# Reordering the tile step of a second attention layer, with its later stages one step sooner

### What is the reference?

```python
q = split(x @ Wq.T + bq)      # 16 heads of 8
k = split(x @ Wk.T + bk)
v = split(x @ Wv.T + bv)
q = _apply_rope(_rmsnorm(q, norm_w), cos, sin)
k = _apply_rope(_rmsnorm(k, norm_w), cos, sin)
scores = jnp.einsum('bqhd,bkhd->bhqk', q, k)
pattern = jnp.square(scores / D_HEAD) * causal
z = jnp.einsum('bhqk,bkhd->bqhd', pattern, v).reshape(B, S, D_MODEL)
return x + z @ Wo.T * SCALE
```

### What was edited?

The stage lists of TensorE and ScalarE are put in another order, and every stage from state, mixing and projection onward moves one step earlier; squares move from lead 0 to lead 1, the step of their scores, and the transposes of queries and keys from lead 1 to lead 2. VectorE keeps its order, with the later leads one higher; its variance buffer's index changes parity. The arithmetic is the same. The two lists before and after, and the rest:

```diff
@@ -501,7 +501,7 @@
                         sp.dma_start(xs[1][at(X1_SHARED + SEQ * i + P * t, P), 1:D + 1], xn2[:, slot(i, t), 1:D + 1])\
                             .then_inc(s(f"a1_nat{t % 4}"), 16)
                     stage(8, load_got)
-                    stage(-3, store)
+                    stage(-2, store)
                 stream(i, step)
             each_body(body)
 
@@ -608,7 +608,7 @@
                             g.indirect_dma_start(xs[1], bass.IndirectOffsetOnAxis(idx[:, slot(i, t), c:c + 1], 0),
                                                  xn2[:, slot(i, t), 0:XW], None).then_inc(s(f"a1_scat{t}"), 16)
 
-                    stage(0, causal)
+                    stage(1, causal)
                     stage(-2 * T, scatter_tile)
                 stream(i, step)
             each_body(body)
@@ -700,7 +700,7 @@
 
                         if not isinstance(i, int) or 0 <= T * i + r + 7 < TOKENS // P + 9:
                             need(a, s("a1_mv"), i, r + 8)
-                            need(a, s("a1_var2"), i, r - 1)
+                            need(a, s("a1_var2"), i, r)
                             a.activation(stds[:, (r + 1) % 2, :], moments[:, (r + 1) % 2, :, 1], ACT.Sqrt,
                                          bias=eps1[:, :]).then_inc(s("a1_std"), 1)
 
@@ -759,17 +759,17 @@
                         copy(keysT[:, :], banks[3][:, P:2 * P])
                         a.activation(feats[t % 4][:, 0, :], banks[3][:, 0:P], ACT.Square).then_inc(s("a1_qT"), 1)
 
-                    stage(0, squares)
+                    stage(5, copy_x1)
                     stage(4, root_heads)
-                    stage(1, copy_q)
-                    stage(5, copy_x1)
-                    stage(-4, copy_x2)
-                    stage(-1, copy_z)
                     stage(2, high)
+                    stage(1, features)
+                    stage(1, squares)
+                    stage(0, copy_z)
+                    stage(2, copy_q)
                     stage(5, copy_qkv)
-                    stage(-8, copy_sums)
-                    stage(1, features)
-                    stage(-4, copy_logits)
+                    stage(-7, copy_sums)
+                    stage(-3, copy_x2)
+                    stage(-3, copy_logits)
                     roots()
 
                 def copy_x2(i, t):
@@ -1187,7 +1187,7 @@
                         v.bn_stats(bn2[:, t % 2, :], row(i, t))
 
                     def moments2(i, t):
-                        v.bn_aggr(moments[:, (t + 1) % 2, 1, :], bn2[:, t % 2, :]).then_inc(s("a1_var2"), 1)
+                        v.bn_aggr(moments[:, t % 2, 1, :], bn2[:, t % 2, :]).then_inc(s("a1_var2"), 1)
 
 
                     stage(3, newton_heads(2))
@@ -1195,20 +1195,20 @@
                     stage(4, sum_squares)
                     inverse()
                     routes(stage, 0)
-                    stage(-2, add_attention)
+                    stage(-1, add_attention)
                     stage(7, add_expert(0))
                     v.drain()
                     stage(7, add_expert(1))
                     newton_both(0)
                     routes(stage, 1)
-                    stage(-2, stats2)
+                    stage(-1, stats2)
                     stage(2, product0a)
                     stage(3, scale_heads)
                     v.drain()
                     stage(7, stats1)
                     newton_both(1)
                     routes(stage, 2)
-                    stage(-2, moments2)
+                    stage(-1, moments2)
                     stage(2, product0b)
                     stage(4, inverse_heads)
                     stage(3, turn)
@@ -1221,9 +1221,9 @@
                     v.drain()
                     routes(stage, 4)
                     stage(4, newton_heads(1))
-                    stage(-1, new_state)
+                    stage(0, new_state)
                     stage(6, normalise1)
-                    stage(-3, normalise2)
+                    stage(-2, normalise2)
                     stage(2, products)
                     v.drain()
 
@@ -1231,7 +1231,7 @@
 
                     wait_earlier(v, s(f"a1_nat{t % 4}"), 16 * (2 * i + t // 4))
                     wait_earlier(v, s(f"a1_scat{t}"), 32 * (i - 1))
-                    v.tensor_scalar(xn2[:, slot(i, t), 1:D + 1], flat(X[:, at(T * i + t, 1), :]), moments[:, (t + 1) % 2, 1, 0:1],
+                    v.tensor_scalar(xn2[:, slot(i, t), 1:D + 1], flat(X[:, at(T * i + t, 1), :]), moments[:, t % 2, 1, 0:1],
                                     recs[:, 0, 1:2],
                                     ALU.subtract, ALU.mult).then_inc(s("a1_ln2"), 1)
 
@@ -1289,7 +1289,7 @@
 
                 def routes(stage, n):
 
-                    for first, lead in ((0, -5), (5, -6), (10, -7), (15, -9)):
+                    for first, lead in ((0, -4), (5, -5), (10, -6), (15, -8)):
                         stage(lead, route(first + n))
 
                 stream(i, step)
@@ -1549,7 +1549,7 @@
                     def qkv(i, t):
                         need(pe, s("a1_xT"), i, t + 1)
                         need(pe, s("a1_qv"), i, t)
-                        wait_earlier(pe, s("a1_scopy"), min((T * i + t - 13) // T, SEQS))
+                        wait_earlier(pe, s("a1_scopy"), min((T * i + t - 12) // T, SEQS))
                         biased(banks[4][:, 0:3 * D], x1T[:, t, :], WA[1][:, 0:3 * D], R_QKV1, 3 * D)\
                             .then_inc(s("a1_qkv"), 1)
 
@@ -1582,22 +1582,22 @@
                         pe.transpose(banks[3][:, 0:P], qk[:, t, 0:D], ident)
                         pe.transpose(banks[3][:, P:2 * P], qk[:, t, D:2 * D], ident).then_inc(s("a1_plain"), 1)
 
-                    stage(-2, project)
                     stage(5, flip_x1)
-                    stage(1, flip_q)
-                    stage(-4, flip_x2)
-                    stage(-1, add_state)
-                    stage(-1, mix)
-                    stage(-8, sums)
-                    stage(5, qkv)
-                    stage(-4, gates)
+                    stage(-1, project)
                     stage(1, shifts)
                     stage(1, scores)
+                    stage(0, add_state)
+                    stage(0, mix)
+                    stage(2, flip_q)
+                    stage(-7, sums)
+                    stage(5, qkv)
+                    stage(-3, flip_x2)
+                    stage(-3, gates)
 
                 def sums(i, t):
 
                     if t == T - 1:
-                        need(pe, s("a1_qv"), i, t + 13)
+                        need(pe, s("a1_qv"), i, t + 12)
                         routing_sums(banks[4], 3 * D, s("a1_mask2"), i, s("a1_sums"))
 
                 def flip_x2(i, t):
```

### What did one profiled run look like?

One profiled execution on the slowest core, in us unless ns is written; L12 is line 12 of the kernel. 1 busy time (PEld: TensorE's weight loads), 2 busy tenths in 40 slices (PEclk: granted clock), 3 DMA queues, 4 the chain that ended last, 5 costly groups with the idle time before them and its releaser, 6 DMA issues.

```text
span 1662.2 us, 40836 instructions
## 1 busy us (share of the span) xinstructions
PE 1360.0 (82%) x13792; PEld 1071.7 (64%) x13792; DVE 1020.1 (61%) x3824; ACT 734.2 (44%) x2207; POOL 707.0 (43%) x760
## 2 busy tenths in 40 slices
PE   4887885199999568888888887887858899999997
PEld 1555554188888435555555555555548899999997
DVE  5788786155555488788888878888642222222268
ACT  1222221022222256666667667667524344444443
POOL 1034546466666412223444434444462256555500
PEclk9898895599999769899999999999879899999999
DMA  4001111355556300011111111111036677777776
GB/s 136 1 27 32 39 35 42 106 152 162 163 159 164 84 7 17 22 24 32 37 37 36 37 31 42 35 37 29 22 122 181 185 218 232 219 222 225 216 199 174
DMA packets 151528, 163.63 MB, mean 98 GB/s; under 512 B 20019, under 2 KB 122299, under 8 KB 151378
## 3 DMA queue, kind: packets, MB, share of 16 engines
q1 hardware_dynamic: 133970, 127.79, 28.3%
q0 software_dynamic: 17408, 33.87, 5.9%
HBM read 116.96 MB, written 46.70 MB: 98 GB/s over the span
## 4 chain that ended last, share of the span: by engine, by line
PE 31%; issue 25%; POOL 17%; DVE 10%; ACT 9%; POOLq 4%; DVEq 3%; DMA 1%; SPq 0%
POOL ys L585 10%; ACT score L724 7%; PE bank L1312 6%; PE bank L1531 4%; PE bank L1525 4%; PE bank L1511 4%; PE bank L1561 3%; POOLq L199 3%; POOL xs L608 2%; POOL xs L573 2%; PE bank L1311 2%; PE bank L1306 1%; POOL word L202 1%; PE bank L1543 1%; DVE X L1060 1%
## 5 line engine op out<-in xcount | busy, mean ns | idle before, releaser
L1349 PE MATMUL bank<-XC,WT 128*128 128x256 f32 x1408 | 343.9, 388 | 13.8 <-DVE XC L1012 13.8
L585 POOL DMA_INDIRECT ys<-YT,spot x288 | 285.3, 990 | 91.8 <-issue 91.8
L600 POOL TENSOR_SCALAR_AFFINE_SELECT score<-score 128x2048 f32<-128x2048 f32 x64 | 139.8, 2184 | 379.8 <-ACT score L724 379.8
L1349 PEld LDWEIGHTS bank<-XC,WT 128*128 128x128 f32 x1408 | 258.8, 194 | 49.5 <-DVE XC L1012 20.3
L639 ACT ACTIVATE HT<-bank,WT 128x256 f32<-128x256 f32 x416 | 174.4, 470 | 236.1 <-PE bank L1349 233.4
L980 DVE TENSOR_TENSOR YT<-bank,BT 128x256 f32<-128x256 f32 x176 | 74.5, 423 | 301.2 <-DMA ys<-YT,spot 176.6
L1360 PEld LDWEIGHTS bank<-WT,HT 128*128 128x128 f32 x1664 | 202.5, 192 | 5.4
L573 POOL DMA_INDIRECT xs<-xn,idx x128 | 123.4, 964 | 188.6 <-DVE idx L360 150.0
L1360 PE MATMUL bank<-WT,HT 128*128 128x128 f32 x1664 | 202.8, 276 | 0.0
L637 ACT ACTIVATE SG<-bank,WT 128x256 f32<-128x256 f32 x144 | 60.4, 471 | 209.6 <-PE bank L1349 209.6
L608 POOL DMA_INDIRECT xs<-xn,idx x128 | 126.4, 988 | 47.2 <-issue 30.9
(11 more groups left out here) (222 smaller groups left out, 2647.6 us busy)
## 6 DMA issues: line engine op xcount, KB each, us to landing
WT<-w_exp SPq DMA_DIRECT2D x88, 514.5 KB, 3.8
XT<-xs SPq DMA_DIRECT2D x144, 130.0 KB, 2.8
WT<-w_exp SPq DMA_DIRECT2D x72, 258.5 KB, 2.8
got<-ys SPq DMA_DIRECT2D x64, 128.0 KB, 2.8
BT<-b_out SPq DMA_DIRECT2D x89, 64.0 KB, 4.0
ys<-YT,spot POOLq DMA_INDIRECT x288
X<-x_in SPq DMA_DIRECT2D x8, 512.0 KB, 4.2
xs<-xn,idx POOLq DMA_INDIRECT x256, 2.4
```

Of the source, the lines that this page charges most:

```text
L585: g.indirect_dma_start(ys[n], bass.IndirectOffsetOnAxis(spot[m][:, a_:a_ + 1], 0), YT[u][:, a_, :], None, bounds_check=2 * TOKENS - 1, oob ...
L600: g.affine_select(out=all_scores, in_=all_scores, compare_op=ALU.is_ge, fill=0.0, base=0, pattern=[[0, H], [1, P]], channel_multiplier=-1)\
L1349: last = pe.matmul(hp[:, c, :], WT[m][:, P * cc:P * (cc + 1)], XC[u], start=True, stop=True)
```

### How fast was the old version?

| what | value |
|---|---|
| median of three runs | 1668.37 us |
| profiled execution, its own time | 1663.98 us |
| its span | 1662.2 us |
| 800 to 1100 us: waits of TensorE (transpose, L1577) for ScalarE's squares (L724) | 50.7 us in 31 times |
| 800 to 1100 us: waits of ScalarE (zT) for the mixing product (L1531) | 36.9 us in 27 times |
| 900 to 1000 us: busy PE, DVE, ACT, POOL | 81.37, 82.88, 67.52, 42.26 us |
| 900 to 1000 us: granted TensorE clock | 0.95 |
| 800 to 1100 us: DVE L1075 on `recs` (128x2) | 31 times, mean 1586 ns |

### What did the forecast say?

The prediction took a ring between TensorE and ScalarE to bound the second attention's 64 steps. About 18 us from a shorter ring, perhaps 5 us of drain and 8 us of clock led to 1640 us, range 1602 to 1674 us.

### Did it help?

Slower: a run takes 2.3% more time than it did.

The kernel after took 1707.87 us (median of four runs, 1694.62 to 1725.1) against 1668.99 us for the kernel before. The ratio is 1.023, with a 95% interval of 1.0162 to 1.0299: slower, where 1640 us was forecast, though the interval leaves open whether by 2%. The profiled execution, the fastest of the four, took 1694.62 us, its span 1692.8 us.

What follows compares the result with a forecast made beforehand.

Steps and rivals of the forecast that it cites:

- the new ring: Second attention, each tile step: 6.35 us of TensorE work plus 2.67 us of ScalarE copies before the router product, 9.0 us.
- The squares leave the ring: Second attention: while ScalarE squares, TensorE adds state and mixes the tile scored a step before, instead of waiting; no work removed.
- A new ring closes through the copy of the router's input: Router product, last on TensorE, waits for ScalarE's copy of x2T: 9.0 against 9.28 us, about 18 us over 64 steps.
- The clock would give some 8 us: Idle TensorE falls from about 1.5 to 1.2 us a step, so fewer lower-clock steps: up to 38 us, 8 counted.
- A drain step fewer would give 5 us: Second attention's pipeline: one drain step fewer gives perhaps 5 us.
- The strongest way to slower: Select falls on VectorE's state update and normalisation; VectorE ends step at 10 us or more, 1695 us; slower by over 2%: 0.07.

### Why was the prediction wrong?

The prediction saw the new ring of the step rightly, overrated what it gains, and gave the clock of TensorE the wrong sign. The main cause of the outcome: in the new order TensorE idles once a step for about 1.4 us, ahead of the router product, and the granted clock behind that wait is so often the lower of its two levels (1.2 GHz, not 2.4) that it averages 0.85 where it was 0.95: between 800 and 1100 us it fell behind 23 of 28 such waits, where in the old order it fell behind 10 of 31 waits for the squares. With five useless matrix products put into that wait, and nothing else, the kernel after took 1619 us instead of 1708, at a clock of 1.00.

From first to last scores, 63 steps, the kernel after takes 648.2 us, and 572.2 us with the wait filled: the lower clock costs it 76 us. The kernel before took 611.0 us, with some of its steps at the lower clock too. Whole steps at a clock of 1.00 are nearly equal in both orders, 9.24 us in the new and 9.28 us in the old, so the 37.2 us between the two kernels are in the main what the lower clock costs more often.

- **The squares leave the ring.** Right. TensorE's wait for them was 50.7 us in 31 steps; of the kernel after's waits between 800 and 1100 us only 1.4 us are for the squares.
- **A new ring closes through the copy of the router's input, and is 0.3 us shorter than the old one, 18 us in all.** Right in place, too hopeful in size. I had 9.0 us for the new ring against 9.28 us. With the wait filled and the clock at its upper level a whole step takes 9.24 us, so the ring gives 0.04 us a step, under 3 us in all. The copies were sized rightly: I had 2.67 us from the transposes of queries and keys to the router product, and in the trace it is 2.6 us. But the sum took off 1.4 us for the QKV projection and the router's transpose, where the chain of the kernel before has 0.27 + 0.84 + 0.11 = 1.22 us, and it left out a wait for the copied logits, 0.2 us a step (6.5 us in 33 steps with the wait filled).
- **The clock would give some 8 us, since less of a step is idle.** This is the step that failed. Less of it was idle (15.9 us of the 100 from 900 us, against 18.6 us), and the clock fell all the same. A step of the kernel after takes 10.29 us on average, 1.21 us more than the 9.08 us with the wait filled, 76 us over 63 steps. In the trace the shifts take 1.71 us instead of 0.89, and the scores up to 2.02 us instead of 1.07. I had read the clock as following the sum of idle time. In these runs it depends on where the idle time lies: with one idle product in the wait the kernel took 1688 us at 0.89, with two in it 1628 us at 1.00, and with the same two put behind the next transpose, beside the wait, 1695 us at 0.88. The Trainium skill, "TensorE: Matmul & The Clock Gate", section "What's actually happening", says of the clock that "the default state is throttled, and activity releases the throttle". The runs agree: five more matrix products a step took the clock from 0.85 to 1.00 and 5% off the time.
- **A drain step fewer would give 5 us.** Not seen: from the last scores to the end it was 453.2 us and is 453.0 us.
- **The strongest way to slower: the causal select falls on VectorE.** I had 1695 us for that case. The select did fall on the normalisation, which rose from 339 to 844 ns, but the update it had held before fell from 1586 to 144 ns. With the select cut to one of sixteen blocks the kernel took 1699 us. So the kernel was slower, close to that figure, but not for this reason.

That the rest of the order was sound is shown by moving one thing: with the router's transpose and copy ahead of those of queries and keys, the kernel took 1604 us, 0.965 of before, at a clock of 0.97. Of the change's parts, then, the late place of that copy cost about 100 us, and the rest was worth about 60.

What stays open is why the kernel before, with a wait of 1.64 us in each step, kept 0.95, while a wait of 1.36 us goes with 0.85 in the kernel after: why the clock fell behind a third of the waits there, and behind four in five here. Filling the wait of the kernel before gained only 1.1%. Around the wait in the kernel after lie short pieces (the eight-column router product, a 0.2 us wait for the copied logits); in the kernel before dense transposes and mixing follow. With two idle products beside the long wait, in that short one, the clock rose to 0.88, so the surroundings may have a part in it; the runs don't settle it. Nor is the length of the longest wait the whole rule: with the router's transpose and copy ahead and the select cut to one of sixteen blocks, TensorE waits 0.88 us a step for the copied logits and has 0.90, where the kernel after with two idle products waits 0.91 us and has 1.00.

### What carries over to other kernels?

When the order of a software pipeline changes, look not only at how long the new ring is but at where TensorE now stands idle, and price the ring with and without the lower clock: here a step was 9.1 us at a clock of 1.00 and 10.3 us at 0.85. In a list that runs strictly in order, a small consumer (an eight-column product) whose copy stands behind a long queue of other copies holds up all that follows it, here for 1.4 us a step; issue its transpose and copy earlier. A few idle products in a suspected wait are a cheap test of whether the clock is the cost: here they gave 5% where the clock was 0.85, and 1.1% in the kernel before, where it was 0.95.

### What did the runs show of the hardware?

TensorE at its lower clock behind waits of 1.1 to 1.4 us, once in a step of 10 us, was not expected: with mean waits of 1.36, 1.14 and 0.91 us at the same place the granted clock was 0.85, 0.89 and 1.00. A wait of that kind does not always bring it down: it fell behind 23 of 28 waits of 1.36 us in the kernel after, and behind 10 of 31 waits of 1.64 us in the kernel before.

GpSimd's select stops some VectorE instructions completely. The timeline of the version with the router's transpose and copy ahead:

```profile
924.06 2.16 POOL L600 TENSOR_SCALAR_AFFINE_SELECT score<-score 128x2048 f32<-128x2048 f32 x1 [3.41 <-ACT score L724]
924.53 1.70 DVE L1077 SCALAR_TENSOR_TENSOR recs<-recs 128x2 f32<-128x2 f32 x1
```

An update of two columns, which takes 137 ns in the kernel after, outside the select, took 1.70 us and ended at 926.23, when the select ended (924.06 + 2.16 = 926.22 us). The Trainium skill, "SBUF — State Buffer", section "Who interferes with whom", calls this an exclusive lock on ports that the two engines share, where the other "fully blocks"; this trace agrees, with 1.70 us for the update. In the kernel after, the state update, which reads one operand from PSUM, ran within a select in its usual 0.32 us.
